# Attention in a graph network: row gathers in twelve narrow buffers, up to eleven groups ahead

### What is the reference?

```python
h = jnp.maximum(_layernorm(x), 0.0)
x = x + spline_conv2(relu(spline_conv1(h)))        # max over the edges of a target, plus root term
h = jnp.maximum(_layernorm(x), 0.0)
w1, w2, w3 = h @ W1, h @ W2, h @ W3
d = mlp(edge_attr_3)                               # two layers, layer norm, gelu
logits = w1[dst] - w2[src] + d
e = jnp.exp(logits - segment_max(logits, dst)[dst])
a = e / segment_sum(e, dst)[dst]
x = x + segment_sum(a * (w3[src] + d), dst)
```

### What was edited?

In the attention the gathers go to the twelve `xrows` buffers, and their indices to the twelve `xidx` pieces of `gidx`. GpSimd issues the gather of group g+11 and then the scatter of group g-1; before a gather it also waits until the gather of four groups earlier has landed, since four semaphores count them. ScalarE copies twelve groups' indices ahead of the last pass of the MLP, and later those of group g+12. The loops of GpSimd, ScalarE and VectorE in this stage are unrolled twelve times. `XS` is 12 and `SLOTS` is 4.

```diff
--- before.py
+++ after.py
@@ -681,12 +681,18 @@
             stores_done(pool, t["nstore"])
 
             def step(g):
-                if (g + 3).within(G):
-                    n = g + 3
+                if (g + XS - 1).within(G):
+                    n = g + XS - 1
                     wait(pool, at["gidx"], n)
-                    wait(pool, at["x1"], n - SLOTS, "src")
+                    wait(pool, at["x1"], n - XS, "src")
+                    wait_fill(pool, at["gathered"], n - SLOTS, 16 * TPG)
                     pool.sem_inc(pool_gate, 1)
-                    gather(n.slot(SLOTS), M2, 0, C, at["gathered"])
+                    slot = n.slot(XS)
+                    for j in range(TPG):
+                        pool.indirect_dma_start(
+                            out=xrows[slot][:, j, :], out_offset=None, in_=M2,
+                            in_offset=bass.IndirectOffsetOnAxis(xidx[slot][:, j:j + 1], 0),
+                        ).then_inc(at["gathered"][n.slot(SLOTS)], 16)
                 if (g - 1).within(G):
                     n = g - 1
                     wait(pool, at["sidx"], n)
@@ -694,7 +700,7 @@
                     pool.sem_inc(pool_gate, 1)
                     scatter(n, at, out, out_bound, C)
 
-            each(pool, step, 3, 1, ahead=3)
+            each(pool, step, XS - 1, 1, ahead=XS - 1, unroll=XS)
             scatter_done(pool, at)
 
 
@@ -899,13 +905,13 @@
             conv(2)
 
             def copy_gidx(g):
-                wait_fill(act, at["gathered"], g - SLOTS, 16 * TPG)
-                act.activation(gidx[g.slot(SLOTS)][:, 0:TPG], tiles_of(idxI, g), ACT.Copy).then_inc(at["gidx"].sem, 1)
+                wait_fill(act, at["gathered"], g - XS, 16 * TPG)
+                act.activation(xidx[g.slot(XS)], tiles_of(idxI, g), ACT.Copy).then_inc(at["gidx"].sem, 1)
 
             for i in range(SLOTS):
                 wait_fill(act, cs[2]["gathered"], Group(None, G - SLOTS + i), 32 * TPG)
             end_of(act, cs[2]["idx"])
-            for g in range(SLOTS):
+            for g in range(XS):
                 copy_gidx(Group(None, g))
 
             last_pass(*LAST_PASS[1])
@@ -936,8 +942,8 @@
                     wait_fill(act, at["rload"], e, 32)
                     wait(act, at["full"], e - 1, "half1")
                     act.activation(bank[1][:, EG // 2:EG], runs[e.parity][:, :], ACT.Copy).then_inc(at["runs"].sem, 1)
-                if (g + 3).within(G, SLOTS):
-                    copy_gidx(g + 3)
+                if (g + XS).within(G, XS):
+                    copy_gidx(g + XS)
                 if g.within(G):
                     rise = decay = bank[2 + g.parity]
                     wait(act, at["s1"], g, "rise")
@@ -961,7 +967,7 @@
                     wait(act, at["rstd"], e, "ln")
                     act.activation(rstd[:, :], rstd[:, :], ACT.Exp, scale=-0.5).then_inc(at["rstd"].sem, 1)
 
-            each(act, step, 3, 1, ahead=3)
+            each(act, step, 3, 1, ahead=XS, unroll=XS)
 
 
         @block.tensor
@@ -1650,7 +1656,7 @@
                 wait_fill(dve, at["bload"], g, 16)
                 X = x1[g.slot(SLOTS)].rearrange("p (t e) c -> p t e c", e=2)
                 wait(dve, fin, g - SLOTS, "out")
-                V_.tensor_tensor(X[:, :, 1, :], gath[g.slot(SLOTS)][:, :, 0, 0:C], b2[g.parity][:, :, 0:C], ALU.add)\
+                V_.tensor_tensor(X[:, :, 1, :], xrows[g.slot(XS)], b2[g.parity][:, :, 0:C], ALU.add)\
                     .then_inc(at["x1"].sem, 1)
                 wait(dve, at["ft"], g)
                 V_.tensor_tensor(X[:, :, 0, :], bank[1][:, 0:TPG * C].rearrange("p (t c) -> p t c", c=C),
@@ -1725,7 +1731,7 @@
                     weigh_values(g)
                     running_sums(g)
 
-            each(dve, step, 2, 1)
+            each(dve, step, 2, 1, unroll=XS)
 
 
 # ---- launch: one core; inputs and outputs as the reference has them ----
```

### What does the profiler show before the change?

How to read it: one execution, slowest core, us unless ns; L and a number is a source line. 1 busy time by engine, 2 the same in 40 slices (tenths; PEclk the granted TensorE clock), 3 DMA queues, 4 the chain that set the end, 5 groups by cost and what they waited for, 6 DMA issues and landing times.

```text
span 2311.2 us, 33690 instructions
## 1 busy us (share of the span) xinstructions
PE 1642.0 (71%) x7736; PEld 1093.3 (47%) x7736; DVE 1337.0 (58%) x2556; ACT 850.9 (37%) x2332; POOL 1199.0 (52%) x1209
## 2 busy tenths in 40 slices
PE   3388887777789937777777787778557666667564
PEld 2265555555556625555555565556333333333332
DVE  4037676666669825555555555556456555555554
ACT  2154444444445532222222222222544434444443
POOL 6404655555554464544544554551256556656664
PEclk7588888888889958998989988999788878888997
DMA  9933333333334334555555555554222223223230
GB/s 129 153 43 73 80 85 78 79 79 79 80 83 98 87 89 120 150 143 136 147 134 146 148 143 137 148 150 112 62 53 64 55 52 63 54 56 61 55 62 20
DMA packets 455952, 218.73 MB, mean 95 GB/s; under 512 B 306937, under 2 KB 439178, under 8 KB 455880
## 3 DMA queue, kind: packets, MB, share of 16 engines
q1 hardware_dynamic: 359504, 138.37, 23.7%
q0 software_dynamic: 44928, 65.52, 14.0%
q10 hardware_dynamic: 51448, 14.14, 5.3%
HBM read 128.08 MB, written 92.64 MB: 95 GB/s over the span
## 4 chain that ended last, share of the span: by engine, by line
PE 34%; issue 15%; another core or an unknown queue 12%; ACT 5%; DVE 3%; DMA 1%; ACTq 0%; POOL 0%; DVEq 0%; SPq 0%; POOLq 0%
PE bank L1061 16%; PE bank L1115 3%; PE bank L1054 2%; PE bank L1132 2%; PE bank L1124 2%; PE bank L1202 2%; PE bank L1195 1%; PE bank L1221 1%; PE bank L1216 1%; PE bank L1104 1%; PE bank L1093 1%; DMA arena<-T 1%; PE bank L1141 1%; ACT arena L933 1%
## 5 line engine op out<-in xcount | busy, mean ns | idle before, releaser
L1061 PE MATMUL bank<-Wk,arena 128*128 128x320 f32 (+1 forms) x2352 | 721.1, 496 | 67.9 <-ACT arena L805 39.9
L623 POOL DMA_INDIRECT gath<-T,gidx x392 | 385.2, 983 | 371.7 <-ACT gidx L730 213.5
L1061 PEld LDWEIGHTS bank<-Wk,arena 128*128 128x128 f32 (+1 forms) x2352 | 361.5, 207 | 306.6 <-issue 201.6
L805 ACT ACTIVATE arena<-bank 128x256 f32<-128x256 f32 (+1 forms) x392 | 159.2, 406 | 518.9 <-PE bank L1054 291.2
L630 POOL DMA_INDIRECT T<-srow,sidx x196 | 217.4, 1109 | 231.6 <-ACT srow L838 171.7
L623 POOL DMA_INDIRECT gath<-M,gidx x196 | 188.3, 961 | 268.0 <-ACT gidx L903 138.7
L1483 DVE TENSOR_TENSOR arena<-bank,A 128x320 f32<-128x320 f32 x392 | 190.7, 486 | 166.7 <-PE bank L1061 94.7
L647 POOL DMA_INDIRECT gath<-in_x_dram,gidx x196 | 193.4, 986 | 148.2 <-ACT gidx L725 89.1
L1054 PE MATMUL bank<-ident,arena 128*128 128x128 f32 x882 | 177.5, 296 | 99.5 <-DVE arena L1463 77.0
L630 POOL DMA_INDIRECT out_dram<-srow,sidx x196 | 198.1, 1011 | 73.9 <-issue 60.9
L1054 PEld LDWEIGHTS bank<-ident,arena 128*128 128x128 f32 x882 | 121.5, 153 | 141.5 <-DVE arena L1463 83.5
(11 more groups left out here) (214 smaller groups left out, 2843.7 us busy)
## 6 DMA issues: line engine op xcount, KB each, us to landing
T<-arena SPq DMA_DIRECT2D x96, 272.0 KB
arena<-T SPq DMA_DIRECT2D x48, 544.0 KB
T<-zero ACTq DMA_DIRECT2D x1, 13281.2 KB, 117.5
B<-arena SPq DMA_DIRECT2D x49, 256.0 KB
arena<-B SPq DMA_DIRECT2D x49, 256.0 KB
arena<-in_x_dram SPq DMA_DIRECT2D x48, 256.0 KB
out_dram<-arena SPq DMA_DIRECT2D x48, 256.0 KB
begins_cut<-begins_d SPq DMA_DIRECT2D x49, 128.5 KB
```

What stands on the lines that cost most here:

```text
L623: pool.indirect_dma_start(out=gath[slot][:, j, k, 0:width], out_offset=None, in_=table, in_offset=bass.IndirectOffsetOnAxis(gidx[slot][:, ...
L805: act.activation(ZT[j // 2][:, first:first + chunks, :], bank[j % 2][:, 0:chunks * P], ACT.Relu)\
L1061: return pe.matmul(bank[2 + r][:, 0:KO], stationary[rows], Wk[n - 1][rows, weights].rearrange("p k o -> p (k o)"), start=start, stop=stop)
```

### How long did it take before?

| | us |
|---|---|
| time, median of 3 (lowest, highest) | 2324.21 (2319.04, 2327.49) |
| profiled execution, its own time | 2312.95 |
| its span | 2311.2 |
| PE busy | 1642.0 (71%) |
| DVE busy | 1337.0 (58%) |
| POOL (GpSimd) busy | 1199.0 (52%) |
| ACT busy | 850.9 (37%) |
| attention, 1650 to 2250 us: ACT waits at L933 for "remote" | 166.8 in 31 waits |
| attention, 1900 to 2100 us: busy PE, DVE, POOL, ACT of 200 | 129.5, 116.8, 120.1, 88.6 |

### What happened to the run time?

The edit cost 2.8% of the run time.

The kernel takes 2390.59 us after the change (2365.02 to 2406.98), against 2322.64 us before (2316.4 to 2328.7), each a median of ten runs: 68 us more, a ratio of 1.0276 with an interval of 1.0242 to 1.0311. That of before took 2312.95 us, so the differences read from the two traces add up to more than 68 us. The pattern that they show is not that one execution's: two kernels of the experiments, traced within 1% of their medians, have it too, with 15.00 and 15.85 us a group in the middle of the attention.

The account below looks back on a forecast made before the run. The prediction took a GpSimd–ScalarE loop of 13.66 us a group in the attention as the bound. A period of 10.3 us would save 112 us; about a third, 35 us, was taken, giving 2290 us, range 2215 to 2340.

Parts of the forecast that it names:

- the gathered data isn't waited for: Attention stage: VectorE's add of gathered rows follows without idle time, so three groups ahead is already enough for the data.
- GpSimd's wait for the indices was a cost: Attention, before each gather: GpSimd waits for ScalarE's index copy, 138.7 us in 28 waits; the change cuts this edge.
- the loop that sets 13.66 us a group: Attention: ScalarE's row copy, eight GpSimd issues (10.3 us), row copy again, next gather after 3.69 us waiting; an inference.
- the wait ahead of it that the profile calls remote: Attention, ahead of ScalarE's row copy: 6.07 us in slow groups, 2.42 us while GpSimd was idle.
- a third of 112 us would go, 35 us: Attention: 112 us if GpSimd's 10.3 us became the period of some 40 groups at 13.1 us; about a third taken.
- eight more groups' gathers fit in the MLP's last pass: Before the attention: eight more groups are gathered while the MLP's last pass runs; no separate time given.
- the last eleven groups issue scatters alone: End of the attention: GpSimd issues only scatters for eleven groups, total gathers and bytes unchanged; no separate time given.
- The way to the other side: Attention: remote wait grows 0.5 us in 40 groups, 52 gathers before the first scatter, 2345 us; slower had chance 0.22.

### Why was the prediction wrong?

The prediction said 2290 us, faster, with 2340 us as the slowest; the kernel took 2390.59 us against 2322.64, 2.8% slower.

- **Main cause.** GpSimd's wait for ScalarE's index copy kept each group's eight indirect DMA issues (10.3 us) apart from the next eight. With indices ready ahead the wait went, two groups' sixteen issues ran in one block of 20.6 us, and TensorE, ScalarE and SyncE stood for some 9 us in it: in one such block ScalarE waited 8.57 us for a result of TensorE whose record had ended 10 us earlier. Counted in the traces, the attention went from 37 blocks of eight, with two of sixteen and three of fifteen, to 18 blocks of sixteen. A pair of groups then took 31.4 us (2 x 15.68) in place of 26.3 (2 x 13.16). With only the index copy moved a group earlier in the kernel before (four buffers, three groups ahead, short loops) the time went from 2320.85 to 2399.23 us, a ratio of 1.0323 with an interval of 1.0276 to 1.0370; that of the whole change is 1.0276 (1.0242 to 1.0311). With a wait for ScalarE put back in the changed kernel the middle groups went from 15.68 us to 13.70, and the ratio to 1.0157: not half of the loss came back, since the start stayed dear (33.2 us more than before in the traces) and some blocks still ran together.
- **That the gathered data isn't waited for: right.** VectorE's add of the gathered rows still starts right behind the instruction ahead of it, and with the gathers of the changed kernel back at three groups ahead, but free of the wait, the ratio was 1.0294, so the distance makes little difference to the total.
- **That GpSimd's wait for the indices was a cost, an edge of the loop that sets 13.66 us a group: the step that failed.** The period did hang on GpSimd, as the loop said, but the wait was what spaced its work. XR here is ScalarE's copy of the transposed rows, L933 before and L939 after. The prediction took the wait ahead of it that the profile calls remote for one that would shrink with the wait of GpSimd. That wait is the mark of TensorE, ScalarE and SyncE being slowed while GpSimd issues. With GpSimd idle, or issuing four scatters a group, a group takes 9.7 us; with six issues (half the gathers left out) 10.1; with eight and a pause 13.2; with sixteen in a block a pair takes 31. So GpSimd's 10.3 us did not become the period: its issues, when they run on, cost the others time. Without half of the gathers the ratio to before was 0.9404.
- **That a third of 112 us would go, 35 us: wrong in sign.** The third stood for doubt about the loop and came from no row. In the profiled executions 33 middle groups took 83.0 us more, 2.5 us each.
- **That eight more groups' gathers fit in the MLP's last pass: half right.** They start there, but as one block of 48 issues, 59.6 us long, which ran on past the first XR and held up the other engines: the first group's XR came 19.2 us later after the first gather than before, and the next four groups took 15.3 us more.
- **That the last eleven groups issue scatters alone: right,** and worth something, 10.45 us a group in place of 13.19, 30.1 us in all. The block at the start takes that back (34.5 us).
- **The way to the other side was named and mis-sized.** It had the remote wait grow by 0.5 us a group and the first scatters stand behind 52 gathers, 2345 us. The sign was right; a group of the middle grew by 2.5 us, five times as much, and the gathers and scatters of two groups, not of one, ran together.
- **The longer code wasn't in the sum.** With the loops of the kernel before unrolled twelve times, and nothing else changed, the ratio was 1.0072 (1.0037 to 1.0107). The Trainium skill, Runtime: NRT & Kernel Launch, section "Instruction fetch mechanics", says that a taken branch outside the loaded pages stalls the fetch and that this is one reason why kernels prefer full unrolling. Here loops unrolled twelve times in place of four, so loops still, were not faster but 0.7% slower, with 82 instruction packets for 58: this case doesn't bear the preference out, and the measurement decides. What in the longer code costs the time wasn't told apart.

A reader of such a profile could have seen a warning in the trace of before. XR waited 2.42 us in a stretch in which GpSimd issued nothing, and 6.07 us in a group with eight issues. Four times two XRs stood 18.1 to 21.5 us apart, and each time two groups' issues had run together. In one of these places GpSimd issued once at 1837.44 us and fifteen times on end from 1840.11 us, and ScalarE stood for 10.66 us (timelines of GpSimd and ScalarE in the kernel before):

```profile
1840.11 0.97 POOL L623 DMA_INDIRECT gath<-M,gidx  x1 [1.68 <-issue]
...
1860.10 0.69 ACT L960 ACTIVATE arena<-bank,eps_col 128x512 f32<-128x512 f32 x1 [10.66 <-remote]
```

### What carries over to other kernels?

An engine's wait that nobody downstream waits for isn't free time to be won: ask what it keeps apart. Where another engine's slow groups show waits that the profile calls remote, or issue, lay the indirect DMA issues of GpSimd beside them, and compare with a stretch that has none. Here the indirect DMAs cost the others time by how many ran on end: four or six a group next to nothing (9.7 and 10.1 us a group), eight some 3.5 us, sixteen some 12 us a pair; without half of the gathers the kernel took 6% less. Issuing them earlier made longer blocks, and so a larger cost. Where they must run ahead, keep them in short blocks with a wait on the slowest chain.

### What did the runs show of the hardware?

- While GpSimd issued sixteen indirect DMAs with gaps of mostly 0.30 us, SyncE's own instructions became slow some 11 us into the block: a semaphore instruction, whose semaphore had long been there, took 700 ns in place of 17, and an arithmetic instruction 700 in place of 229. At the same time TensorE's result of the centring matmul (L1222), whose end the profile has at 1853.97 us, reached ScalarE at 1864. The Trainium skill, Perfetto Trace Analysis, section "Summary: the profiler window per engine type", calls the end of a TensorE record an estimate, with the semaphore's way hidden; this trace agrees, with 10 us between that end and the release, in which it shows nothing. That this is why the profile puts such waits down to "remote" is likely, but not shown.
- The cost grows faster than the block: about 0.4 us a group with six issues in a row (10.1 less 9.7), about 3.5 us a group with eight issues in a row (13.2 less 9.7), about 12 us a pair with sixteen (31.4 less 2 x 9.7). In the block of 48 issues at the start of the attention, ScalarE's first two copies of transposed rows stood 29.9 us apart, before 9.6. The VectorE instructions in a stand kept their durations: a scan (L1702) at 1856.10 us took 1.28 us, and 1.28 us on average from 1860 to 1900 us.
- It isn't the gathers' bytes: with rows of 64 bytes gathered instead of 256 the middle groups of the attention still took 15.00 us each (15.68 with the whole rows), and the ratio to before was 1.0369. The Trainium skill, SBUF — State Buffer, section "SBUF: two separate sides", says that on the engine side only the port pair shared by VectorE and GpSimd makes anyone wait, and TensorE and ScalarE never; they did stand here, for 10.01 and 8.57 us in one block, so by that page it is something other than those ports; no run here tests the ports. Which path GpSimd's issues fill, their descriptors, their packets or the records that are kept of each execution, wasn't told apart.
- The clock adds a part. From 1700 to 2280 us the granted clock was 0.77, in the kernel before 0.87, and from 2280 to 2390 us, with scatters alone, 0.99 (windows of the kernel after: us, busy time of PE, PEld, DVE, ACT and POOL with counts, clock, DMA share, GB/s):

```profile
1700.00:2280.00 580.00, 340.69 (x1044) 175.71 (x1044) 283.58 (x446) 221.54 (x483) 285.72 (x292) 0.77 0.23 49
2280.00:2390.00 110.00, 81.32 (x307) 43.39 (x305) 83.62 (x131) 63.54 (x132) 43.26 (x44) 0.99 0.18 51
```

With levels of 1.2 and 2.4 GHz, a mean of 0.77 is 46% of the stretch at the lower one (1 less 0.46 / 2), and 0.87 is 26%. In one stand TensorE idled 10.01 us before the matmul of the means (L1227), and that pair of matmuls then took 2.04 us; right behind a wait of 1.34 us the same pair took 1.10 us at 1849.68 us in the kernel before (L1221 there). Both durations occur in both kernels. An estimate of the clock's part: TensorE was busy 340.69 us of 580, so 9.2 us of a group's 15.68, after the change, and 377.94 of the same 580, so 8.6 of 13.16, before. That is 0.6 us of the 2.5 us a group at most.
